# Whole-tile maxima by TensorE transposes, no separate blocks for roots and semaphore clears, and a deeper pipeline in the first cross attention

**Profiler page.** How to read it: one execution, slowest core, us unless ns; L and a number is a source line. 1 busy time by engine, 2 the same in 40 slices (tenths; PEclk the granted TensorE clock), 3 DMA queues, 4 the chain that set the end, 5 groups by cost and what they waited for, 6 DMA issues and landing times. The chain is left out here.

```text
span 2552.4 us, 26233 instructions; the slowest of 8 cores (2541.1 to 2552.4 us)
## 1 busy us (share of the span) xinstructions
PE 1874.2 (73%) x8460; PEld 759.3 (30%) x8460; DVE 1868.3 (73%) x2667; ACT 1737.3 (68%) x2635; POOL 440.4 (17%) x490
## 2 busy tenths in 40 slices
PE   7889776566665555548889989897336996896696
PEld 4544321111111001111134333345103355323344
DVE  3873379999999999957789998996685112783515
ACT  2225369999999899969999999992683203364202
POOL 1221041211211205000010100101682002211001
PEclk9999998999899999979999999998557998998898
DMA  6102021210211220212212322210206001413000
GB/s 163 41 21 103 8 66 29 54 35 19 54 35 19 54 41 13 37 25 34 43 33 39 58 39 54 36 22 25 82 17 190 1 0 54 77 32 104 16 0 11
DMA packets 58670, 113.96 MB, mean 45 GB/s; under 512 B 11371, under 2 KB 43179, under 8 KB 53515
## 3 DMA queue, kind: packets, MB, share of 16 engines
q1 hardware_dynamic: 57735, 111.47, 19.2%
q10 hardware_dynamic: 800, 0.82, 0.1%
HBM read 78.22 MB, written 26.12 MB: 41 GB/s over the span
## 5 line engine op out<-in xcount | busy, mean ns | idle before, releaser
L1054 DVE TENSOR_REDUCE s1r_ntops<-s1m_ps_rows 128x1 f32<-128x1024 f32 x640 | 726.0, 1211 | 16.9 <-PE s1m_ps_rows L1022 16.9
L1075 ACT ACTIVATE s1m_ps_rows<-s1m_ps_rows,s1r_ntops 128x1024 f32<-128x1024 f32 x640 | 696.4, 1088 | 18.7 <-DVE s1r_ntops L1054 18.7
L1022 PE MATMUL s1m_ps_rows<-s1m_mks,s1m_mqs 128*128 128x512 bf16 x1280 | 396.2, 398 | 299.4 <-ACT s1m_ps_rows L1075 293.4
L1422 ACT ACTIVATE s1a_w<-s1a_ps_keys 128x1024 f32<-128x1024 f32 x640 | 593.6, 1123 | 21.2 <-PE s1a_ps_keys L1333 14.9
L1437 DVE TENSOR_SCALAR s1a_wq<-s1a_w 128x1024 bf16<-128x1024 f32 x640 | 435.9, 706 | 73.8 <-ACT s1a_w L1422 71.6
L1333 PE MATMUL s1a_ps_keys<-s_arena 128*128 128x512 bf16 x1280 | 373.9, 384 | 35.1 <-ACT s1a_w L1422 23.4
L1022 PEld LDWEIGHTS s1m_ps_rows<-s1m_mks,s1m_mqs 128*128 128x128 bf16 x1280 | 77.4, 98 | 619.7 <-ACT s1m_ps_rows L1075 598.9
L1347 PE MATMUL s1a_ps_z<-s1a_wq,s1a_vs 128*32 128x512 bf16 x1280 | 127.6, 389 | 33.5 <-DVE s1a_zs L1443 19.4
L1333 PEld LDWEIGHTS s1a_ps_keys<-s_arena 128*128 128x128 bf16 x1280 | 90.8, 98 | 193.9 <-ACT s1a_w L1422 117.4
L1075 ACT ACTIVATION_READ_ACCUMULATOR s1m_ps_rows<-s1m_ps_rows,s1r_ntops 128x1 f32 x640 | 123.3, 193 | 0.0
L2792 DVE TENSOR_REDUCE s2a_halves<-s2a_ps_m 128x1 f32<-128x512 f32 x160 | 99.4, 682 | 31.6 <-PE s2a_ps_m L2654 31.0
(11 more groups left out here) (333 smaller groups left out, 2853.4 us busy)
## 6 DMA issues: line engine op xcount, KB each, us to landing
s_arena<-ints SPq DMA_DIRECT2D x40, 384.0 KB, 13.7
ints<-s1m_stage SPq DMA_DIRECT2D x12, 768.0 KB, 8.1
s1m_mqs<-ints SPq DMA_DIRECT2D x20, 384.0 KB, 5.4
s1m_mks<-ints SPq DMA_DIRECT2D x20, 384.0 KB, 7.0
s1x_X<-in_x_dram SPq DMA_DIRECT2D x4, 1280.0 KB, 18.2
x<-s1x_X SPq DMA_DIRECT2D x4, 1280.0 KB, 10.2
s_arena<-s1a_zs SPq DMA_DIRECT2D x80, 64.0 KB, 5.5
exps<-k1s_e SPq DMA_DIRECT2D x8, 640.0 KB, 3.0
```

The source lines that it names most:

```text
L1022: last = nc.tensor.matmul(ps[:, q % RING, c * 512:(c + 1) * 512], qs[n % 2][:, h, t * P:(t + 1) * P], ks[n % 2][:, h, c * 512:(c + 1) * 51 ...
L1054: dve.tensor_reduce(ntops[:, m:m + 1], ps[:, place[m] % RING, :], AX_X, ALU.max, negate=True).then_inc(topped, 1)
L1075: act.activation(ps[:, q % RING, :], ps[:, q % RING, :], ACT.Exp, bias=ntops[:, n:n + 1], accum_out=sums[:, n:n + 1]).then_inc(exped, 1)
L1422: act.activation(w[:, n % 4, :], ps_s[:, n % SB, :], ACT.Exp).then_inc(exped, 1)
```

**Old kernel.**

- time, median of 3: 2554.64 us (2550.58 to 2558.49)
- span of the profiled execution, slowest core: 2552.4 us
- spans of the 8 cores: 2541.1 to 2552.4 us
- TensorE matmuls busy: 1874.2 us (73%)
- VectorE busy: 1868.3 us (73%)
- ScalarE busy: 1737.3 us (68%)
- GpSimd busy: 440.4 us (17%)

**Task.**

```python
# layer 0: three softmaxes over 16 tokens each, 8 heads of 40
z_anat  = _attend(q, _heads(anat_tok @ w_k, n_heads), _heads(anat_tok @ w_v, n_heads), scale)
z_dis   = _attend(q, _heads(dis_tok @ w_k_dis, n_heads), _heads(dis_tok @ w_v_dis, n_heads), scale)
z_delta = _attend(q, _heads(delta_tok @ w_k_dis, n_heads), _heads(delta_tok @ w_v_dis, n_heads), scale)
z = 0.5 * z_anat + 0.5 * z_dis + 1.0 * z_delta
out = z @ w_out + b_out + residual
...
# layer 1: self attention, cross attention, feed-forward, each after a layer norm
def fq_sym(x):                      # q, k and v of both attentions
    delta = jnp.maximum(jnp.max(jnp.abs(x)), 1e-08) / 127.0
    return jnp.clip(jnp.round(x / delta), -128.0, 127.0) * delta
def fq_zero(w):                     # the softmax weights
    delta = jnp.maximum(jnp.max(w), 1e-08) / 255.0
    return jnp.clip(jnp.round(w / delta), 0.0, 255.0) * delta
def layer_norm(x, g, b, eps=1e-05):
    mu, var = mean(x), var(x)
    return (x - mu) * jax.lax.rsqrt(var + eps) * g + b
...
# layer 2: self attention, cross attention, feed-forward in float; layer 3: cross attention
```

**Patch.**

`WholeMax` takes a maximum over partitions with two transposes on TensorE and a reduction and a copy on VectorE between them; it replaces `partition_all_reduce` in four places (`qk_steps`, `shift_rows`, `probability_step`, and `deltas`, which is folded into `exponentials`). `Statistics` moves the roots to the end of the stage that makes the statistics, in its own block. Leaving a stage no longer opens a block: spent semaphores are collected and cleared by GpSimd inside the attention block of layer 1, inside that of layer 2, and in one block at the end. In layer 0 the exponentials have four buffers instead of two, the turned weights two banks instead of one, the scores run four tiles ahead of the turns, and the gates are multiplied into the folded values, so that VectorE's multiplication by them goes. The probability step of the second cross attention is no longer a block of its own, and a load of later x goes out one group earlier.

```diff
     def __exit__(self, *e):
-        if e[0] is None:
-            with self.nc.Block() as block:
-                @block.gpsimd
-                def _(pool):
-                    for s in self.sems:
-                        pool.sem_clear(s)
+        self.nc.spent.append((self.signals, self.sems))
         return self.ctx.__exit__(*e)
+
+def clear_spent(nc, pool):
+    for signals, sems in nc.spent:
+        for s in sems:
+            pool.sem_clear(s)
+        signals.close()
+    nc.spent = []
+
+class WholeMax:
+    def __init__(self, nc, st, ps, n, name):
+        self.nc, self.n = nc, n
+        self.top, self.row = st.sb(name + "top", [P, 1]), st.sb(name + "row", [P, P])
+        self.turned, self.spread = st.sem(name + "whole_turned"), st.sem(name + "whole_spread")
+        self.rows, self.result = ps[0:n, 0:P], ps[:, 2 * P:2 * P + n]
+
+    def turn(self, pe, columns):
+        self.nc.tensor.transpose(self.rows, columns, self.nc.ident[:]).then_inc(self.turned, 1)
+
+    def turn_back(self, pe):
+        pe.wait_ge(self.spread, 2)
+        self.nc.tensor.transpose(self.result, self.row[0:self.n, :], self.nc.ident[0:self.n, 0:self.n]).then_inc(self.turned, 1)
+
+    def reduce(self, dve):
+        n = self.n
+        dve.wait_ge(self.turned, 1)
+        dve.tensor_reduce(self.top[0:n, :], self.rows, AX_X, ALU.max).then_inc(self.spread, 1)
+        dve.wait_ge(self.spread, 1)
+        dve.tensor_copy(self.row[0:n, :], self.top[0:n, :].broadcast_to([n, P])).then_inc(self.spread, 1)
+        dve.wait_ge(self.turned, 2)
...
 # layer0
-    e, peT = arena.sb([P, 2, W]), arena.sb([P, 2, W])
+    EB = 4
+    e, peT = arena.sb([P, EB, W]), arena.sb([P, 2, W])
...
-    ring, ps_t, ps_o = st.ps("ring", [P, 4, 512]), st.ps("ps_t", [P, 512]), st.ps("ps_o", [P, 2, 512])
+    ring, ps_t, ps_o = st.ps("ring", [P, 4, 512]), st.ps("ps_t", [P, 2, 512]), st.ps("ps_o", [P, 2, 512])
...
             def turn(n, k, j):
                 pe.wait_ge(weighted, n + 1)
-
-                pe.wait_ge(turn_copied, n + 1)
+                if n >= 2:
+                    pe.wait_ge(turn_copied, n)
                 for g in range(G0):
-                    last = nc.tensor.transpose(ps_t[:, g * P:(g + 1) * P], e[:, j, g * P:(g + 1) * P], nc.ident[:])
+                    last = nc.tensor.transpose(ps_t[:, j, g * P:(g + 1) * P], e[:, n % EB, g * P:(g + 1) * P], nc.ident[:])
...
-            pipeline(NT, [(turn, 2), (scores, 0), (out, 3)])
+            pipeline(NT, [(turn, 4), (scores, 0), (out, 5)])
...
-                    act.activation(vwo[:, b, g, :], bank_of(n)[:, 0:D], ACT.Copy).then_inc(copied, 1)
+                    act.activation(vwo[:, b, g, :], bank_of(n)[:, 0:D], ACT.Copy, scale=GATES[g]).then_inc(copied, 1)
...
-            pipeline(NT, [(copy, 2), (exp, 0)])
+            pipeline(NT, [(copy, 4), (exp, 0)])
+            statistics.roots(act)
...
-                dve.wait_ge(turned, n + 1)
+                if n >= EB:
+                    dve.wait_ge(turned, n - EB + 3)
...
-                dve.tensor_tensor(gated[:, j, :], inv[:, j, :], gates[:], ALU.mult).then_inc(gatesd, 1)
-                dve.wait_ge(gatesd, n + 1)
-                dve.tensor_tensor(ev, ev, spread(gated[:, j, :]), ALU.mult).then_inc(weighted, 1)
+                dve.tensor_tensor(ev, ev, spread(inv[:, j, :]), ALU.mult).then_inc(weighted, 1)
...
-            pipeline(NT, [(weigh, 1), (centre, 0), (add, 3), (stat, 4)])
+            pipeline(NT, [(weigh, 1), (centre, 0), (add, 5), (stat, 6)])
+            statistics.invert(dve)
...
-def prepare_norm(nc, st, count):
-    rooted = st.sem("rooted")
-    with nc.Block() as block:
-        @block.scalar
-        def _(act):
-            act.activation(nc.rstd[:, 0:count], nc.meanvar[:, 0:count, 1], ACT.Sqrt, bias=nc.eps[:]).then_inc(rooted, 1)
-        @block.vector
-        def _(dve):
-            dve.wait_ge(rooted, 1)
-            dve.reciprocal(nc.rstd[:, 0:count], nc.rstd[:, 0:count])
+class Statistics:
+    def take(self, dve, n):
+        nc = self.nc
+        dve.bn_stats(nc.stats[:, n, :], nc.X[:, n, :]).then_inc(self.made, 1)
+        dve.wait_ge(self.made, n + 1)
+        dve.bn_aggr(nc.meanvar[:, n, :], nc.stats[:, n, :]).then_inc(self.gathered, 1)
+
+    def roots(self, act):
+        nc, count = self.nc, self.count
+        act.wait_ge(self.gathered, count)
+        act.activation(nc.rstd[:, 0:count], nc.meanvar[:, 0:count, 1], ACT.Sqrt, bias=nc.eps[:]).then_inc(self.rooted, 1)
+
+    def invert(self, dve):
+        nc, count = self.nc, self.count
+        dve.wait_ge(self.rooted, 1)
+        dve.reciprocal(nc.rstd[:, 0:count], nc.rstd[:, 0:count])
...
 # qk_steps; shift_rows, probability_step and exponentials likewise
-            dve.wait_ge(whole, 1)
-            dve.tensor_scalar(delta, all_two[:], 1e-8, 1.0 / QMAX, ALU.max, ALU.mult).then_inc(step, 1)
+            whole.reduce(dve)
+            dve.tensor_scalar(delta, whole.result, 1e-8, 1.0 / QMAX, ALU.max, ALU.mult).then_inc(step, 1)
...
-        @block.gpsimd
-        def _(pool):
-            pool.wait_ge(step, 5)
-            pool.partition_all_reduce(all_two[:], two[:], P, RMAX).then_inc(whole, 1)
+        @block.tensor
+        def _(pe):
+            pe.wait_ge(step, 5)
+            whole.turn(pe, two[:])
+            whole.turn_back(pe)
...
 # attend, GpSimd
             gather(0)
+            clear_spent(nc, pool)
             pool.wait_ge(w_loaded, all_w)
...
-                if g == GB - 1 and b:
+                if g == GB - 2 and b:
                     sp.wait_ge(normed, TB * b)
...
 # attend_float, GpSimd
+            clear_spent(nc, pool)
             pool.wait_ge(gathered, NG)
...
 # program, at its end
+        with nc.Block() as block:
+            @block.gpsimd
+            def _(pool):
+                clear_spent(nc, pool)
```

More of the change, by code:

```diff
@@ L87, in __init__ @@
     def __init__(self, nc, name):
-        self.nc, self.name, self.ctx, self.sems = nc, name, ExitStack(), []
+        self.nc, self.name, self.ctx, self.signals, self.sems = nc, name, ExitStack(), ExitStack(), []
     def __enter__(self):
@@ L100, in sem @@
     def sem(self, name):
-        s = self.ctx.enter_context(self.nc.semaphore(f"{self.name}_{name}"))
+        s = self.signals.enter_context(self.nc.semaphore(f"{self.name}_{name}"))
         self.sems.append(s)
@@ L185, in layer0 @@
     xT_loaded = [st.sem(f"xT_loaded{j}") for j in range(2)]
[L186 to L189, removed]
+    (scored, topped, centred, exped, totalled, inverted, weighted, turned, turn_copied, outed, added, biased) = (
+        st.sem(n) for n in ("scored", "topped", "centred", "exped", "totalled", "inverted", "weighted", "turned",
+                            "turn_copied", "outed", "added", "biased"))
+    statistics = Statistics(nc, st, NT)
     names = ["w_k", "w_k_dis", "w_v", "w_v_dis"]
@@ L375, in copy @@
                 act.wait_ge(outed, n + 1)
-                act.activation(peT[:, j, :], ps_t[:, 0:W], ACT.Copy).then_inc(turn_copied, 1)
-            pipeline(NT, [(copy, 2), (exp, 0)])
+                act.activation(peT[:, j, :], ps_t[:, j, 0:W], ACT.Copy).then_inc(turn_copied, 1)
+            pipeline(NT, [(copy, 4), (exp, 0)])
+            statistics.roots(act)
         @block.vector
         def _(dve):
-            for g, gate in enumerate((0.5, 0.5, 1.0)):
-                dve.memset(gates[:, g * H0:(g + 1) * H0], gate).then_inc(gates_set, 1)
-            dve.wait_ge(gates_set, 3)
             dve.wait_ge(blk_filled, 2)
@@ L426, in stat @@
                 dve.wait_ge(biased, n + 3)
-                layer_stats(nc, dve, n, stat_made)
-            pipeline(NT, [(weigh, 1), (centre, 0), (add, 3), (stat, 4)])
+                statistics.take(dve, n)
+            pipeline(NT, [(weigh, 1), (centre, 0), (add, 5), (stat, 6)])
+            statistics.invert(dve)
 def add_bias(nc, pool, n, j, summed, bo, added, biased):
@@ L834, in qk_steps @@
 def qk_steps(nc, st, absmax, small, inv, mult, wv):
-    most, two, all_two = st.sb("most", [P, QKC]), st.sb("two", [P, 2]), st.sb("all_two", [P, 2])
+    most, two = st.sb("most", [P, QKC]), st.sb("two", [P, 2])
     delta, inverse = small[:, 8:10], small[:, 11:13]
-    step, whole = st.sem("step"), st.sem("whole")
+    step = st.sem("step")
     low, high = slice(0, 64), slice(64, P)
-    with nc.Block() as block:
+    with nc.psum_tensor("qk_ps_max", [P, 512], F32) as ps, nc.Block() as block:
+        whole = WholeMax(nc, st, ps, 2, "qk_")
         @block.sync
@@ L1107, in shift_rows @@
 def shift_rows(nc, st, sums, ntops, small, dram):
-    lbias, zscale, inv_step, p_step, p_max = (small[:, i:i + 1] for i in (3, 4, 5, 6, 7))
+    lbias, zscale, inv_step, p_step = (small[:, i:i + 1] for i in (3, 4, 5, 6))
     least, logs, rest = st.sb("least", [P, 2]), st.sb("logs", [P, BH * TB]), st.sb("rest", [P, BH * TB])
@@ L1116, in shift_rows @@
     ps = st.ps("ps_rowsT", [P, 3, 1024], BF16)
```

(90 more changed lines are left out.)

62 lines of the change are left out of this document (24 added, 38 removed).

**Forecast.** The prediction took TensorE to become layer 0's bound and savings at the seams, where nothing overlaps, to count in full. Layer 0 9, maxima 23, seams 13, stage ends 23, less 5, made 63 us: 2494 us, between 2472 and 2518.

**Effect.** The edit saved 1.8% of the run time.

The changed kernel took 2510.02 us (median of 4, 2506.34 to 2552.32) against 2554.06 us of the kernel before, measured with it. The ratio is 0.9821, with a 95% interval of 0.9803 to 0.9839: 1.8% or about 46 us less.

The account below looks back on a forecast made before the run.

Parts of the forecast that it names:

- Layer 0, expected to give 9 us: Layer 0: four tiles of lead remove most of TensorE's idle time before the turns; 9 us over all 32 tiles, not more.
- The maxima, expected to give 23 us: Four maxima over partitions: VectorE's 28.7 us of waits for GpSimd go, replacements cost 1.3 us each; about 23 us left.
- the longest wait, 10.5 us: Longest of VectorE's four waits for GpSimd at the maxima, counted in full, though it may be partly hidden work that stays.
- The ends of stages, expected to give 36 us less 5: Five seams with roots give 13 us, nineteen other stage ends 23; clears moved to the program's end give back about 5.
- the 2.7 us assumed: Saving at each of five seams with roots; of 5.2 us behind layer 0, table load, root and reciprocal (2.0) stay.
- the other nineteen stage ends: Stage ends without roots, with fewer semaphores or nested: estimated at 1.2 us each, 23 us.
- The way to the other side: Clears delay GpSimd in layer 1's attention and end the program late, layer 0 runs into TensorE: 2562 us; slower 0.02.
- The sum: Whole kernel: 9 + 23 + 13 + 23 - 5 = 63 us saved, so about 2494 us.

**Why the time fell, by less than it could and about as forecast.**

**What gave the time.** The kernel became faster because three kinds of waits went, by about equal parts: the clears at stage ends, the waits for GpSimd's maxima, and TensorE's idle time in layer 0. With the clears of semaphores put back at every stage end the changed kernel took 2508.5 us, with the maxima put back on GpSimd 2511.6, with layer 0 put back 2502.8; as it is, 2487.2, where all cores ran layer 0 at full clock. By ratios to the kernel before (0.9816, 0.9824, 0.9800 against 0.9731) the parts are 0.85, 0.93 and 0.69%, or 22, 24 and 18 us. By the intervals each part is good to about 5 us, and two of them compare kernels on different chips. They make 63 of the 69 us (2.69%). The roots are the likely rest, which isn't shown, as no run took them back alone, nor the earlier load of later x in self attention. With the clears put back, three seams with roots are 1.5, 1.3 and 1.4 us shorter than before (5.9 to 4.4, 6.2 to 4.9, 9.0 to 7.6), which makes some 7 us for five such seams, an estimate.

**What kept the measured gain at 1.8%.** In the executions of the result two of the eight cores lagged, and the time is that of the slowest. In the profiled one these two were granted 0.81 of TensorE's clock through layer 0, in each window of 20 us from 70 to 170 us, and the other six 1.00. On the six, layer 0's last statistics start at 169.3 to 170.9 us, 16 to 19 us earlier than before; on the two at 191.3 and 191.5, 4 to 6 us later than the same cores before. The low clock lasted into the next stage, to 229 us, and cost 3.7 us more there. The slowest of the six spans 2486.8 us, so that the pair put 17.5 us on the time of this execution (2504.3), and 21.1 and 26.4 us on that of the other two (2505.8 over 2484.7, 2509.9 over 2483.5). That is what separates 2510.0 us from 2487.2. Of these other two there is no trace, only spans and mean clocks, which look the same (0.918 to 0.924 on a pair, 0.929 to 0.936 else). In the profiled execution before the clock was 1.00 on all cores from 70 to 170 us.

This is a level between TensorE's two clocks of 1.2 and 2.4 GHz: 0.81 of 2.4 GHz. The Trainium skill, page "TensorE: Matmul & The Clock Gate", part "Seeing it yourself", tells of a limiter of peak current that takes a whole die to 13/16 (81.2%) of the clock once three of its cores run dense matmuls. The level agrees with the trace (0.81). The extent doesn't: two of four cores of a die had it, while TensorE was busy for 20.00 of 20 us on the other two at 1.00. The measurement decides.

**Was the order of layer 0 the cause of the low clock?** Not shown. TensorE was busy for 40.0 of 40 us in layer 0 in five more profiled kernels (layer 0 changed alone, clears put back, more work for VectorE, the changed kernel again, maxima back on GpSimd), at clock 1.00 on all 40 cores. With layer 0 as before no core fell either. So a TensorE without gaps isn't enough. Nor was the low clock bound to layer 0 and its order: the same pair was granted 0.81 again at 1736 to 1744 us, in self attention, where TensorE was busy for 6.79 of 8.00 us on core 3. Whether the chip or the moment decides stays open. What is shown is the price in layer 0: 22 us once it happens, because layer 0 is now bound by TensorE and stretches with its clock.

**Layer 0, expected to give 9 us.** The direction was right and the size wrong. The forecast read TensorE's idle time (94.5 less 85.3 us) as all that could be won, and it took the 9 us of that stretch for the whole of layer 0. From the first maximum of scores to the last, 31 tiles took 132.6 us before and 113.0 after on core 0: 4.28 and 3.65 us a tile. The idle share of one tenth explains 12 to 13 us of these 19.6. The rest came out of the time called busy: 3.9 us a tile before (36.2 of 40) and 3.65 after. Which waits that busy time had held the traces don't show, as the ends of matmuls in them are modelled. A busy share of 90% therefore wasn't a tenth away from the bound, but 15%. Filling and draining the longer pipeline gave back 2 us, so that layer 0 ended 17.7 us earlier on core 0. How the gain divides between the longer lead, the second bank and the multiplication by the gates that went, no run shows; but VectorE had time to spare in the new order, as 0.48 us more work for it on every tile cost only some 3 us in all.

**The maxima, expected to give 23 us.** They gave 24, in other places, so that the right sum was partly luck. The forecast added VectorE's four waits for GpSimd (28.7 us) and took off 1.3 us for each maximum on TensorE; the new ones take 1.4 (1752.53 to 1753.92 us). But the longest wait, 10.5 us, gave nothing that the traces show: from the probability step to the first residual 31.5 us became 31.1 on core 0, and 29.8 became 29.9 in the mean of the eight cores. The products behind it start only when the later context's weights have landed, on core 0 15.8 us after the step in the kernel before and 17.2 in the changed one. The forecast had named this as possible and still counted the wait in full. In its stead the maximum ahead of the exponentials gave 12.7 us (17.8 to 5.2), twice its wait of 6.3: GpSimd not only began its all-reduce late, it also came back to ordinary work 7.5 us after it. The Trainium skill, page "GPSIMD Engine Reference", section "2.1 Instruction dispatch", says that the first call to a freshly loaded kernel costs about 6 us with no instruction in the profile. The trace fits this with 5.7 us ahead of the all-reduce when the maxima were put back; the 7.18 us behind it are more than the figure. The profile calls both "issue", and that they are the loading of code no run here shows.

**The ends of stages, expected to give 36 us less 5.** Clears and roots together gave 22 and about 6 net. The seams with roots gave more than the 2.7 us assumed (5.9 to 1.8 behind layer 0, 9.0 to 4.6 ahead of layer 2's cross attention), as the table load of 1.28 us left the seam, where the forecast had kept it. With some 4 us for each of these five, the other nineteen stage ends gave about 0.7 us each, an estimate (22 and 6 and the 4.3 given back, less 20), and not 1.2: many stages only hold buffers and have few semaphores. The moved clears gave back 4.3 us at the end, as expected (5).

**The way to the other side.** The forecast feared that collected clears would hold up GpSimd at the start of layer 1's attention. They cost nothing that shows: from the row shifts to the first value of attention 34.3 us passed instead of 41.3.

**The sum.** 63 us were forecast. 69 were measured where no core fell to 0.81 and 46 where two did. (63 us off 2554.6 are 2491.6, and not the 2494 that was written.) The sum came near by errors that cancel: layer 0 was 9 us too low, the stage ends 3 us too high, and the maxima right by the exchange of one place for another. The time of 2510.0 against 2494 forecast is in the range for a sum that was nearly right and a low clock that it didn't contain.

**What to carry to other kernels.**

Where engines meet (a whole-tensor maximum, a root ahead of the next stage, clears at a stage's end), every microsecond counts in full, unless a transfer lands later than the wait ends: look for that transfer before adding the wait to a sum. An engine that leaves its ordinary work for one special instruction costs time twice, ahead of it and behind it, and two tiny transposes on an idle TensorE were cheaper by 4 to 12 us at three places of four, and by about 1 us where a load landed later. A stage that is filled until TensorE has no gap is worth measuring on every core and on more than one chip, since its time then follows the granted clock.

**What the runs showed of the hardware.**

- A granted clock of 0.81, constant from 70 to 190 us, on two of the four cores of a die, while the other two and the other die had 1.00 for the same instructions. It came back on the same two cores at 205 to 225, 1736 to 1744 and 1756 to 1778 us.
- The same kernel took 2506 to 2513 us in one set of runs and 2486 to 2489 us in a later one (whether on the same chip isn't recorded), while the kernel before took 2554.06 and 2556.96 us beside it.
- GpSimd's `partition_all_reduce` is busy for 0.38 us, but starts 5.7 us after its input and is followed by 7.2 us in which the profile shows nothing of GpSimd, when arithmetic comes next; a memset came 0.06 us behind it in one place (the kernel with the maxima back on GpSimd) and 1.0 us in another (the kernel before).
- TensorE's busy share overstated its load: at 36.2 of 40 us there was room for 15% less time per tile.
